# One change to an image kernel on Trainium2: the MLP of a slot in two parts, each followed by one attention chunk

### Which function is being tuned?

```python
# layer 0
xp = x @ w_in + b_in
h = gelu(batch_norm(depthwise_conv_3x3(x)))
offset, mask = h @ w_off + b_off, softmax(h @ w_msk + b_msk)      # 4 groups x 9 points
y = dcn_core(xp, offset, mask) @ w_out + b_out                    # 4 corners of every point, bilinear
x = x + gamma1 * layer_norm(y, ln1_g, ln1_b)
m = gelu(x @ w_fc1 + b_fc1) @ w_fc2 + b_fc2
x = x + gamma2 * layer_norm(m, ln2_g, ln2_b)
# layer 1, t = the tokens of x
t = t + causal_attention(layer_norm(t), Wq, Wk, Wv)
t = t + top2_of_8_experts(layer_norm(t), router_w, router_b, expert_w, expert_b)
```

### Which lines change?

`PARTS` cuts the seven tiles of a slot into the first four and the last three. The MLP of the first four now runs in the middle of the slot, that of the last three at its end; each part normalizes, stores its tokens, loads its share of the residual for the next slot, and loads one chunk for attention. The attention of the chunk that the first part releases runs in the second half of the same slot, that of the other chunk in the first half of the next slot. The first half of a slot carries four tiles (two in attention, one beside the experts, one inside the MLP), the second half three (one, one, one). Semaphores that counted slots now count parts. In the last slot the tiles are placed otherwise: none inside an MLP, and the last one by itself ahead of the last part. Behind the last slot one chunk is left. A constant (`lower`) is loaded from another queue. The diff, cut to its core:

```diff
@@ -28,6 +28,7 @@
 BLK = 7
 SLOTS2 = 7
 CONV_AFTER = 2
+PARTS = ((0, 4), (4, BLK))
 TABLES = 3
 LEAD = 8
...
@@ -338,6 +339,10 @@
             n = [(jj + 2 - par) // 2 for jj in range(NJ)]
             return i * (NT * sum(n)) + NT * sum(n[:j]) + q * n[j]
 
+        def follows(k):
+
+            return k % BLK not in (k0 for k0, _ in PARTS)
+
         def turned_in(i, j):
 
...
@@ -362,22 +367,32 @@
                 fixed = isinstance(p, int)
                 for n in range(SLOTS2):
                     s = p * SLOTS2 + n
-                    att = not (fixed and p == 0 and n == 0)
                     fronts = [2 * n + LEAD + h for h in range(2)]
                     live = [not (fixed and f + 2 * NJ * p >= N * NJ) for f in fronts]
-                    for h in range(2):
-                        i, j = attended(p, 2 * (n - 1) + h)
-                        first, second, third = ((p, n, 3 * h + k) for k in (1, 2, 3))
+                    last = fixed and p == PAIRS - 1 and n == SLOTS2 - 1
+                    for h, (k0, k1) in enumerate(PARTS):
+
+                        att = not (fixed and p == 0 and n == 0 and h == 0)
+                        i, j = attended(p, 2 * n - 1 + h)
+                        g = i * NJ + j
+                        first, second, third, between = (
+                            ((p, n, 1), (p, n, 2), (p, n, 3), (p, n, 4)),
+                            ((p, n, 5), None, (p, n, 6), (p, n, BLK)))[h]
+                        if last:
+
+                            first, second, third, between = (
+                                ((p, n, 1), (p, n, 2), (p, n, 3), None),
+                                (None, (p, n, 4), (p, n, 5), None))[h]
                         if att:
                             attention(i, j, h, s, (p, fronts[h]), first, second)
                         else:
                             tile(*first)
                             tile(*second)
                         experts_front((i, j) if att else None, (p, fronts[h]) if live[h] else None, third,
-                                      s, i * NJ + j if att else 0)
-                    last = fixed and p == PAIRS - 1 and n == SLOTS2 - 1
-                    mlp(s, n, last, (p, fronts[1] + 1), i * NJ + j + 1 if att else 0,
-                        None if last else (p, n, BLK))
+                                      2 * s + h, g if att else 0)
+                        if last and h:
+                            tile(p, n, 6)
+                        mlp(s, n, h, last, (p, fronts[h] + 1), g + 1 if att else 0, between)
 
             first_image()
...
@@ -387,10 +402,9 @@
             with eng.Fori(1, PAIRS - 1) as p:
                 slots(p)
             slots(PAIRS - 1)
-            for h in range(2):
-                i, j = attended(PAIRS, h - 2)
-                attention(i, j, h, SLOTS, (PAIRS, 0), None, None)
-                experts_front((i, j), None, None, SLOTS, i * NJ + j)
+            i, j = attended(PAIRS, -1)
+            attention(i, j, 0, SLOTS, (PAIRS, 0), None, None)
+            experts_front((i, j), None, None, 2 * SLOTS, i * NJ + j)
 
         block = ctx.enter_context(nc.Block())
 
...
@@ -446,7 +461,13 @@
                 sp.wait_ge(iw_out[0], PRIMED + 32)
                 for r in range(3):
                     ring_load(0, r)
-                sp.dma_start(x1[:, :, :], x_slot[0]).then_inc(xb_in, 16)
+                for half in range(2):
+                    load_residual(0, half)
+
+            def load_residual(s, half):
+
+                k0, k1 = PARTS[half]
+                sp.dma_start(x1[:, k0:k1, :], x_slot[s, :, k0:k1]).then_inc(xb_in[half], 16)
 
             def front(p, f):
...
@@ -504,24 +525,25 @@
             def attention(i, j, h, s, fronts, first, second):
                 if first:
                     tile(*first)
+                if second:
                     tile(*second)
 
-            def mlp(s, n, last, fronts, n_att, between):
+            def mlp(s, n, half, last, fronts, n_att, between):
+                k0, k1 = PARTS[half]
                 if between:
                     tile(*between)
-                sp.wait_ge(x2_made, FIRST + s + 1)
+                sp.wait_ge(x2_made, FIRST + 2 * s + half + 1)
                 sp.sem_inc(passed, 1)
-                sp.dma_start(tok_slot[s], z[:, :, :]).then_inc(tok_out, 16)
+                sp.dma_start(tok_slot[s, :, k0:k1], z[:, k0:k1, :]).then_inc(tok_out[half], 16)
                 if not last:
-                    sp.dma_start(x1[:, :, :], x_slot[s + 1]).then_inc(xb_in, 16)
-
-                sp.wait_ge(tok_out, PRIMED + s * 16 + 16)
+                    load_residual(s + 1, half)
+
+                sp.wait_ge(tok_out[half], PRIMED + s * 16 + 16)
                 sp.sem_inc(passed, 1)
-                for h in range(2):
-                    if not (isinstance(s, int) and s == 0):
-                        sp.wait_ge(t1_made, FIRST + s * (2 * NT) + NT * (h - 1))
-                        sp.sem_inc(passed, 1)
-                    sp.dma_start(tin[:, h], tok_pair[s, h]).then_inc(tok_in[h], 16)
+                if not (isinstance(s, int) and s == 0):
+                    sp.wait_ge(t1_made, FIRST + s * (2 * NT) + NT * (half - 1))
+                    sp.sem_inc(passed, 1)
+                sp.dma_start(tin[:, half], tok_pair[s, half]).then_inc(tok_in[half], 16)
 
             def experts_front(unit, ahead, third, s, n_att):
...
@@ -634,20 +655,18 @@
                 act.wait_ge(y_turned, FIRST + t + 1)
                 act.activation(yT[:, :], bank[7][:, 0:128], ACT.Copy).then_inc(yT_kept, 1)
 
-            def mlp(s, n, last, fronts, n_att, between):
-                turned_tile(s * BLK + BLK - 1)
-                for half, (k0, k1) in enumerate(((0, 4), (4, BLK))):
-                    act.wait_ge(x1_turned, FIRST + s * 2 + half + 1)
-                    act.activation(x1T[:, k0 * 128:k1 * 128], bank[half][:, 0:(k1 - k0) * 128], ACT.Copy)\
-                        .then_inc(x1T_kept, 1)
-                for half, (k0, k1) in enumerate(((0, 4), (4, BLK))):
-                    cols_ = (k1 - k0) * 128
-
-                    act.wait_ge(fc2_made, FIRST + s * 2 + half)
-                    for c in range(NH):
-                        act.wait_ge(fc1_made, FIRST + s * (2 * NH) + half * NH + c + 1)
-                        act.activation(hid[:, c, 0:cols_], bank[FC1_BANKS[c % 2]][:, 0:cols_], ACT.Gelu,
-                                       bias=b_fc1[:, c:c + 1]).then_inc(hid_kept, 1)
+            def mlp(s, n, half, last, fronts, n_att, between):
+                k0, k1 = PARTS[half]
+                cols_ = (k1 - k0) * 128
+                turned_tile(s * BLK + k1 - 1)
+                act.wait_ge(x1_turned, FIRST + s * 2 + half + 1)
+                act.activation(x1T[:, 0:cols_], bank[half][:, 0:cols_], ACT.Copy).then_inc(x1T_kept, 1)
+
+                act.wait_ge(fc2_made, FIRST + s * 2 + half)
+                for c in range(NH):
+                    act.wait_ge(fc1_made, FIRST + s * (2 * NH) + half * NH + c + 1)
+                    act.activation(hid[:, c, 0:cols_], bank[FC1_BANKS[c % 2]][:, 0:cols_], ACT.Gelu,
+                                   bias=b_fc1[:, c:c + 1]).then_inc(hid_kept, 1)
                 if between:
                     p, _, k = between
...
@@ -860,7 +879,12 @@
                 step.restart()
                 dve.sem_inc(consts_made, 1)
 
-            def keep_z(t, k):
+            def keep_z(s, k):
+                t = s * BLK + k
+                for half, (k0, k1) in enumerate(PARTS):
+                    if k == k0:
+
+                        dve.wait_ge(tok_out[half], PRIMED + s * 16)
                 dve.wait_ge(z_made, FIRST + t + 1)
                 dve.tensor_tensor(z[:, k, :], bank[7][:, 128:128 + C], b_out[:, :], ALU.add).then_inc(z_kept, 1)
 
...
@@ -897,64 +921,63 @@
                 multiply(p, n, k)
                 sum_up(p, n, k)
 
-            def mlp(s, n, last, fronts, n_att, between):
+            def mlp(s, n, half, last, fronts, n_att, between):
+                k0, k1 = PARTS[half]
+                nk = k1 - k0
+
                 def shifted(k_):
 
-                    return dve.tensor_tensor(x1s[:, :, :], x1[:, :, :],
-                                             ln_c[:, k_].unsqueeze(1).broadcast_to([128, BLK, C]), ALU.add)
+                    return dve.tensor_tensor(x1s[:, k0:k1, :], x1[:, k0:k1, :],
+                                             ln_c[:, k_].unsqueeze(1).broadcast_to([128, nk, C]), ALU.add)
 
                 def normed_and_added(dst, k_):
 
-                    for k in range(BLK):
+                    for k in range(k0, k1):
                         step.did(dve.bn_stats(st[:, k, :], z[:, k, :]))
                     step.wait()
-                    for k in range(BLK):
+                    for k in range(k0, k1):
                         step.did(dve.bn_aggr(mv[:, k, :], st[:, k, :]))
                     step.wait()
-                    for k in range(BLK):
```

(134 more changed lines are left out.)

### What does the profiler show before the change?

One profiled execution on the slowest core, in us unless ns is written; L12 is line 12 of the kernel. 1 busy time (PEld: TensorE's weight loads), 2 busy tenths in 40 slices (PEclk: granted clock), 3 DMA queues, 4 the chain that ended last, 5 costly groups with the idle time before them and its releaser, 6 DMA issues.

```text
span 9184.7 us, 80355 instructions
## 1 busy us (share of the span) xinstructions
PE 4687.7 (51%) x20608; PEld 3001.0 (33%) x20608; DVE 5834.9 (64%) x10636; ACT 2460.6 (27%) x6169; POOL 6728.9 (73%) x7089
## 2 busy tenths in 40 slices
PE   4144465446554555545574455644566445543457
PEld 2022343224332333323342233422343223332234
DVE  4456676566766576656666566766667566655564
ACT  1012233123322223222242223312233122321224
POOL 6777777777777777777777777777777777777760
PEclk7566777667776677767686677766777667766678
DMA  4222222222222222222222222222222222222210
GB/s 100 68 60 71 63 69 66 68 69 63 69 67 69 62 71 67 66 65 67 72 62 71 65 63 69 69 69 66 63 69 71 62 68 63 57 62 63 62 46 7
DMA packets 671195, 596.99 MB, mean 65 GB/s; under 512 B 380910, under 2 KB 557286, under 8 KB 670794
## 3 DMA queue, kind: packets, MB, share of 16 engines
q0 software_dynamic: 227200, 465.40, 18.0%
q1 hardware_dynamic: 442922, 126.60, 6.1%
q10 hardware_dynamic: 672, 0.24, 0.0%
HBM read 521.75 MB, written 69.97 MB: 64 GB/s over the span
## 4 chain that ended last, share of the span: by engine, by line
POOL 65%; issue 23%; DVE 4%; PE 3%; DMA 3%; SPq 1%; ACT 0%; POOLq 0%; DVEq 0%; another core or an unknown queue 0%; ACTq 0%
POOL ring L580 65%; DMA ring<-column_table,idx_r 3%; DVE y L887 1%; PE bank L1277 1%; PE bank L1307 1%; PE bank L1285 1%; DMA wts_r<-corner_weight 0%; DVE cmax L973 0%; SPq L428 0%; DVE o L1164 0%; DVE ring L877 0%; DVE arena L969 0%; SPq L318 0%; PE bank L1261 0%; PE bank L1420 0%
## 5 line engine op out<-in xcount | busy, mean ns | idle before, releaser
L580 POOL DMA_INDIRECT ring<-column_table,idx_r x7056 | 6709.4, 951 | 2183.0 <-issue 2112.8
L877 DVE TENSOR_TENSOR ring<-ring,bank 128x4608 f32<-128x4608 f32 (+1 forms) x196 | 970.4, 4951 | 1773.3 <-POOLq L591 1768.7
L887 DVE TENSOR_REDUCE y<-ring 128x128 f32<-128x4608 f32 (+1 forms) x196 | 1573.3, 8027 | 18.7 <-remote 15.3
L1307 PE MATMUL bank<-v,pT 112*112 112x128 f32 x7168 | 1067.5, 303 | 776.0 <-DVE pT L993 769.9
L1307 PEld LDWEIGHTS bank<-v,pT 112*112 112x112 f32 x7168 | 1009.2, 202 | 1083.5 <-DVE pT L993 828.9
L1285 PE MATMUL bank<-ident,arena 112*112 112x112 f32 x3584 | 590.6, 296 | 712.5 <-ACT arena L691 709.6
L1277 PE MATMUL bank<-kT,qT 128*112 128x448 f32 x1792 | 948.6, 627 | 5.5 <-ACT v L667 5.5
L973 DVE TENSOR_REDUCE cmax<-arena 112x1 f32<-112x448 f32 x896 | 538.0, 616 | 515.8 <-ACT arena L676 504.9
L1420 PE MATMUL bank<-w_ex,xnT 128*112 128x512 f32 x896 | 686.4, 908 | 337.1 <-ACT arena L771 337.1
L691 ACT ACTIVATE arena<-arena,nmax 112x448 f32<-112x448 f32 x896 | 590.9, 660 | 700.8 <-DVE nmax L979 700.2
L1285 PEld LDWEIGHTS bank<-ident,arena 112*112 112x112 f32 x3584 | 450.9, 153 | 863.3 <-ACT arena L691 748.4
(11 more groups left out here) (150 smaller groups left out, 5580.7 us busy)
## 6 DMA issues: line engine op xcount, KB each, us to landing
ring<-column_table,idx_r POOLq DMA_INDIRECT x7056
column_table<-proj SPq DMA_DIRECT2D x196, 112.0 KB
corner_weight<-wts_s SPq DMA_DIRECT2D x56, 252.0 KB, 3.2
wts_r<-corner_weight SPq DMA_DIRECT2D x196, 72.0 KB
x<-in_x SPq DMA_DIRECT2D x28, 448.0 KB, 4.8
tokens<-z SPq DMA_DIRECT2D x28, 448.0 KB, 3.5
tin<-tokens SPq DMA_DIRECT2D x56, 224.0 KB, 3.9
out<-o SPq DMA_DIRECT2D x56, 224.0 KB, 2.5
```

The costliest lines, as they stand in the source:

```text
L580: pool.indirect_dma_start(ring[:, r, e * CORNERS:(e + 1) * CORNERS, :].rearrange("p s c -> p (s c)"), None, source, bass.IndirectOffsetOnA ...
L877: dve.tensor_tensor(corners, corners, wts_p.unsqueeze(2).broadcast_to([128, GP * CORNERS, CG]), ALU.mult)\
L887: dve.tensor_reduce(y[:, k % BLK % 2].rearrange("p (g c) -> p g c", g=G), ring[:, bass.ds(t % RING, 1)].rearrange("p o (g e) c -> p (o g) ...
L1307: ins = pe.matmul(bank[1][0:TT, 0:C], pT[:, c % 2, t], v[:, NT * c + t], start=(c == 0 and t == 0), stop=(c == j and t == NT - 1))
```

### How long did it take before?

| quantity | value |
|---|---|
| median of 3 runs | 9182.17 us (9180.48 to 9196.99) |
| the profiled execution, its own time | 9186.57 us |
| its span in the profile | 9184.7 us |
| POOL (GpSimd) busy | 6728.9 us, 73% |
| DVE (VectorE) busy | 5834.9 us, 64% |
| PE (TensorE) busy | 4687.7 us, 51% |
| ACT (ScalarE) busy | 2460.6 us, 27% |
| chain of waits, by engine | POOL 65%, issue 23%, DVE 4%, PE 3%, DMA 3% |

### Faster or slower?

Run time went down by 1.0%.

The changed kernel takes 9093.39 us (median; 9091.45 to 9095.47), the kernel before 9181.33 us beside it: a ratio of 0.990, 95% interval 0.9883 to 0.9918, or 88 us saved. The profiled execution's span went from 9184.7 to 9092.7 us, 92 us.

The account below looks back on a forecast made before the run. The prediction took GpSimd's gathers to bound the kernel up to the last tile, leaving only the tail to change: -94.5 - 15 + 20 = -89 us, so 9094 us, between 9076 and 9124.

Parts of the forecast that it names:

- The stretch up to the last tile does not change: Up to the last tile GpSimd's 36 gathers a tile, 45.4 us with gaps, set the pace; no gather is removed.
- The split costs VectorE time, but free time: Splitting the MLP adds VectorE work and waits, estimated 20 us a slot, a third of its 63 us waiting for tiles.
- The way it could have failed: In 21 halves with five to seven chunks, VectorE lags, GpSimd stalls 5 us each: about 9200 us; slower given 0.03.
- One chunk, 94.5 us, leaves the end: Attention and experts of the first of the two final chunks move ahead of the last tile: -94.5 us.
- The last MLP part takes 22 us in place of 37.5: At the end, the last MLP handles three tiles in place of seven: estimated 22 us in place of 37.5, so -15.
- VectorE reaches the last part 20 us later than before: At the end, the last MLP begins near 8962 in place of 8941.6: +20 us.
- its 8950: Time near which VectorE was to reach the last tile, with three tiles and the experts woven in.

### Why was the prediction right?

9094 us was predicted and 9093.39 measured. The main cause: behind the last gather, attention and experts of one chunk instead of two stand in front of the end. Putting only the order of attention back, with the MLP still in two parts, gave 9169.88 us, 76.5 us of the 88. There the extra chunk took 92.5 us. The move is worth less than that because it also costs: without it VectorE begins the last part 11.1 us earlier (8944.77 against 8955.89), and the chunk that it attends next does not wait 5.8 us for its tokens.

- **The stretch up to the last tile does not change: right.** GpSimd bounds it with 36 gathers a tile at 951 ns and gaps of 0.30 us. It started its last gather at 8911.79 us before and 8910.24 after, and waited 37.6 and 37.1 us for tile weights, nearly all at the start. The Trainium skill, "Perfetto Trace Analysis", section "What 'DMA-bound' means", says that a DMA-bound kernel can be bound by the sequencer of an issuing engine: its track is then solid with DMA slices, and that window is descriptor generation and not the moving of data. The trace agrees as far as it goes: gathers follow each other every 1.25 us while the DMA engines are busy for a quarter of the time; what fills the 951 ns it does not show.
- **The split costs VectorE time, but free time: right, and over-estimated.** 20 us a slot were estimated from 63 free. VectorE's wait for tiles fell by (1768.7 - 1420.2) / 28 = 12.4 us a slot, to 51, and by 9.4 us with the split alone (1505.6 us in all). The way it could have failed was that VectorE falls behind in the halves with five to seven chunks to attend and GpSimd stalls, for about 9200 us. That was not near: with another 28 us a slot of idle reductions on VectorE the kernel took 9092.76 us, unchanged; with 67 us it took 9594.59 us, in one execution. (The prediction counts 21 such halves; by the order of work there are 23.)
- **One chunk, 94.5 us, leaves the end: right.** That chunk's tokens come out of the first part, and it is attended from 8836.16 on, for most of its time while the last tiles are still being gathered. What is left behind the last part is the longest chunk's attention and experts, 101 us (8988.69 to 9089.7), as before (101.7).
- **The last MLP part takes 22 us in place of 37.5: too short.** It took 27, from 8955.89 to 8982.9, so the term was -10.6 and not -15 (-15.5 by the prediction's own two figures). The estimate names no term for TensorE's clock, which was granted at 0.53 there, about half; the same matmuls had taken 3.8 us less at full clock before (below).
- **VectorE reaches the last part 20 us later than before: too long.** It was 14.3 us (8955.89 against 8941.61), as VectorE came to the last tile at 8942.69 and not near 8950. The prediction does not say what its 8950 is made of, so which part was too long stays open. It speaks of three tiles woven in; the order of work puts two, the fifth and the sixth, between the start of that chunk and the last tile. With these two, 13 us of VectorE work each, the chunk took 106.5 us (8836.16 to 8942.69), and 92.5 us with none, where the order of attention was put back. So about half of the tiles' work fell into attention's waits.

The two wrong sizes, +4.4 and -5.7 us, nearly cancel: -94.5 - 10.6 + 14.3 = -90.8 beside 92.0 us in the spans (the prediction's own terms make -89.5, which it wrote as -89). That the total came within 1 us is partly luck; its terms were off by 4 to 6. Part of the gain hangs on how the last slot places its tiles: with the ordinary placing the kernel took 9113.02 us, 20 us more. There a tile's work inside the first part held that part up by 9.8 us, and ahead of attention VectorE stood 25.4 us for a tile still being gathered, for some 20 of them with the chunk's tokens already loaded.

The split and the move are not two gains to be added: split without move gave 12 us, and the move needs the split, as a chunk's 448 tokens can only be attended in the same slot once the first four tiles have left the MLP. A move without a split was not tried.

### What carries over to other kernels?

Where one engine paces a whole run, work on another is free up to nearly the wait that it spends on the pacing engine (here 51 us a slot for VectorE), and as long as the pacing engine's own work stays as it is, time is to be had only ahead of its first and behind its last item. There, release dependent work in smaller pieces, so that less of it is left when the last item arrives, and in the last round take care that no engine waits in order for a late item while it has work of the closing chain to do. Test the free time by adding idle work, once below and once above the figure that the waits give.

### What did the runs show of the hardware?

The last MLP part handled its three tiles at about half of TensorE's clock. The chain of waits (start, us, what) of the kernel before, for the last three of its seven tiles:

```profile
8965.18 1.57 PE bank L1243 x4
...
8967.41 2.96 PE bank L1248 x24
```

The same in the kernel after:

```profile
8968.28 2.94 PE bank L1265 x4
...
8971.88 5.39 PE bank L1270 x24
```

Busy time by stretch (window, length, then busy us and count of PE, PEld, DVE, ACT and POOL, granted clock, DMA share, GB/s), before:

```profile
8942.00:8951.00 9.00, 0.00 (x0) 0.00 (x0) 8.52 (x42) 0.00 (x0) 0.00 (x0) 0.50 0.10 25
8951.00:8964.00 13.00, 11.53 (x49) 7.11 (x50) 1.34 (x3) 5.01 (x7) 0.00 (x0) 0.78 0.01 1
8964.00:8971.00 7.00, 5.59 (x32) 3.75 (x30) 1.11 (x3) 2.32 (x4) 0.00 (x0) 1.00 0.00 0
```

And after:

```profile
8956.00:8963.00 7.00, 1.24 (x3) 0.68 (x3) 5.23 (x26) 0.28 (x1) 0.00 (x0) 0.50 0.00 0
8963.00:8978.00 15.00, 12.10 (x35) 8.04 (x35) 1.25 (x4) 3.98 (x6) 0.00 (x0) 0.53 0.00 0
```

In both kernels TensorE enters the MLP at a granted 0.50, 1.2 GHz, after a stretch in which VectorE normalizes and TensorE does little. Before, the first four tiles were done while the clock rose (0.78), and the last three ran at 1.00, 2.4 GHz. After, the clock stayed at 0.53 over the 15 us of the part of three tiles: 5.39 us in place of 2.96 for the same 24 matmuls, 2.94 in place of 1.57 for four larger ones, 3.8 us together of the 5 that the estimate lacked. The Trainium skill, "TensorE: Matmul & The Clock Gate", section "Part 1: The HAM clock gate", says that the slow clock is the default and that activity releases it; the rows of the kernel before agree.

That the clock makes the difference shows in the run with 28 us of idle reductions a slot, whose last slot is that of the changed kernel. There the clock had risen by the time of the 24 matmuls (0.63 from 8965.4 to 8977.3, the part's TensorE work), and they took 2.94 us:

```profile
8974.28 2.94 PE L1275 MATMUL bank<-w_fc,arena 128*128 128x128 f32 x24 [0.67 <-ACT arena L668]
```

The part took 24.6 us in that run, 2.4 less than in the changed kernel. So its length differs between executions by when the clock rises. Why the clock rose within the first four tiles of the kernel before, and so late in a part of three, is not shown; that the part is shorter does not explain it, as its 15 us are more than the 13 us in which the clock rose before.
